# Row maxima of two score groups moved in among the value matmuls of a cross-attention kernel

## The edit

In groups 0 and 1 of every step but the last, one maximum unit, 4g, now stands after the group's four score tiles and ahead of its jobs. The other three stand after the first, second and third value matmul pair of the group. Group 2 keeps its order. VectorE's queue follows: its three later reductions of the group stand behind everything else that it does in the group. The order of the ring changes with it.

```diff
--- before.py
+++ after.py
@@ -85,8 +85,10 @@
 def phase_maxima(n, g):
 
     if n + 1 >= STEPS:
-        return {}
-    return {i: [4 * g + u for u in us] for i, us in ((1, [0]), (2, [1]), (3, [2, 3]))}
+        return {}, {}
+    if g == GROUPS - 1:
+        return {i: [4 * g + u for u in us] for i, us in ((1, [0]), (2, [1]), (3, [2, 3]))}, {}
+    return {3: [4 * g]}, {i: [4 * g + i + 1] for i in range(3)}
 
 
 FIRST = [("LN", 0, 1, 0), ("LN", 0, 1, 1), ("LN", 0, 0, 0), ("LN", 0, 0, 1), ("K", 0, 0), ("Q", 0), ("LN", 0, 2, 0), ("LN", 0, 2, 1),
@@ -132,10 +134,13 @@
         for g in range(GROUPS):
             for i in range(GT):
                 whole(("T", n, GT * g + i))
-                for u in phase_maxima(n, g).get(i, []):
+                for u in phase_maxima(n, g)[0].get(i, []):
                     whole(("MAX", n + 1, u))
             ks = phase_jobs(n, g)
             jobs(ks, ks[0] if g and ks else None)
+            for i in range(GT):
+                for u in phase_maxima(n, g)[1].get(i, []):
+                    whole(("MAX", n + 1, u))
         job(("SUM", n), 0)
     jobs([("WO", STEPS - 1, i) for i in range(2)], None)
     return content, index, turn, bank, count
@@ -467,12 +472,14 @@
                 for g in range(GROUPS):
                     for i in range(GT):
                         scores(n, GT * g + i)
-                        for u in phase_maxima(n, g).get(i, []):
+                        for u in phase_maxima(n, g)[0].get(i, []):
                             maximum(n + 1, u)
                     for k in phase_jobs(n, g):
                         job(k)
                     for i in range(GT):
                         values(n, GT * g + i)
+                        for u in phase_maxima(n, g)[1].get(i, []):
+                            maximum(n + 1, u)
                 job(("SUM", n))
             for i in range(2):
                 job(("WO", STEPS - 1, i))
```

## The computation

```python
x, ctx = inputs                       # (4, 512, 256), (4, 1024, 256), float32
l  = layernorm(x)                     # the queries' rows; the keys' rows are ctx
xn, ln = layernorm(ctx)*gx+bx, layernorm(l)*gl+bl
q  = ln @ Wq * 64**-0.5               # 8 heads of 64
k  = concat(rope(xn @ Wk), ln @ Wk)   # 1024 + 512 keys
v  = concat(xn @ Wv, ln @ Wv)
x  = x + softmax(q @ k.T) @ v @ Wo    # per batch and head
# then the feed-forward part, on the 2048 rows of x, with fake quantisation:
y    = qdq(layernorm(x))
up, gate = qdq(y @ qdq4(Wup).T), qdq(y @ qdq4(Wgate).T)
gate = qdq(gate * qdq16(sigmoid(gate)))
out  = x + qdq(gate * up) @ qdq4(Wdown).T
```

## The kernel as it stood

| | |
|---|---|
| time, median of 3 runs | 979.21 us (977.72 to 980.05) |
| the profiled execution | 978.11 us, span 975.9 us |
| granted TensorE clock, mean | 0.937 of full speed |
| TensorE busy | 820.5 us (84%) |
| VectorE busy | 708.2 us (73%) |
| GpSimd busy | 610.6 us (63%) |
| ScalarE busy | 482.6 us (49%) |

### Its profile

One profiled execution on the slowest core, in us unless ns is written; L12 is line 12 of the kernel. 1 busy time (PEld: TensorE's weight loads), 2 busy tenths in 40 slices (PEclk: granted clock), 3 DMA queues, 4 the chain that ended last, 5 costly groups with the idle time before them and its releaser, 6 DMA issues. The chain is left out here.

```text
span 975.9 us, 12972 instructions
## 1 busy us (share of the span) xinstructions
PE 820.5 (84%) x4756; PEld 532.2 (55%) x4756; DVE 708.2 (73%) x891; ACT 482.6 (49%) x680; POOL 610.6 (63%) x373
## 2 busy tenths in 40 slices
PE   2679989999999979999998899999788669862088
PEld 1456555556655645655655566555544358641078
DVE  4564866985866697667758877888895285599965
ACT  5334455654454645544464635444343244797450
POOL 3538885877778776867886677789596400165400
PEclk9779989999999999999999999999999779995579
DMA  7110000001000000020000003000010000000001
GB/s 261 27 50 12 22 1 23 9 14 54 12 12 12 22 1 22 7 60 12 12 11 12 11 12 87 1 23 11 11 33 2 0 1 1 0 1 0 0 22 65
DMA packets 19388, 23.17 MB, mean 24 GB/s; under 512 B 3584, under 2 KB 13952, under 8 KB 19328
## 3 DMA queue, kind: packets, MB, share of 16 engines
q1 hardware_dynamic: 19328, 22.36, 8.0%
HBM read 11.87 MB, written 2.10 MB: 14 GB/s over the span
## 5 line engine op out<-in xcount | busy, mean ns | idle before, releaser
L664 DVE TENSOR_REDUCE mx<-ring 128x2 f32<-128x1024 f32 x192 | 229.3, 1222 | 124.0 <-PE ring L421 123.4
L823 POOL TENSOR_TENSOR acc<-acc,prob 128x1024 f32<-128x1024 f32 x96 | 230.5, 2401 | 20.5 <-ACT prob L526 8.3
L526 ACT ACTIVATE prob<-ring 128x1024 f32<-128x1024 f32 x128 | 127.8, 1026 | 132.0 <-PE ring L442 131.9
L454 PE MATMUL O<-prob,vals 128*64 128x512 f32 x512 | 119.6, 598 | 0.0
L823 POOL TENSOR_TENSOR acc<-acc,xs 128x1024 f32<-128x1024 f32 x48 | 114.9, 2394 | 7.5 <-POOL acc L823 2.7
L442 PE MATMUL ring<-qh,kh 64*128 64x512 f32 x384 | 92.7, 478 | 12.4 <-DVE mx L664 8.8
L421 PE MATMUL ring<-kh,qh 64*128 64x512 f32 x384 | 80.0, 438 | 23.2 <-DVE kh L656 17.7
L808 POOL TENSOR_TENSOR kcos<-kcos,rot 128x512 f32<-128x512 f32 x32 | 42.9, 1341 | 67.9 <-DVE kh L656 67.9
L442 PEld LDWEIGHTS ring<-qh,kh 64*128 64x128 f32 x384 | 37.2, 190 | 82.1 <-issue 39.0
L805 POOL TENSOR_TENSOR rot<-rot,cs 128x512 f32<-128x512 f32 x32 | 42.8, 1337 | 58.8 <-DMA rot<-kraw 58.8
L442 PE MATMUL ring<-qh,kl 64*128 64x512 f32 x384 | 78.5, 404 | 0.0
(11 more groups left out here) (231 smaller groups left out, 1970.5 us busy)
## 6 DMA issues: line engine op xcount, KB each, us to landing
rot<-kraw SPq DMA_DIRECT2D x128, 64.0 KB, 2.0
toks<-in_ctx SPq DMA_DIRECT2D x8, 512.0 KB, 4.6
out<-xs SPq DMA_DIRECT2D x8, 256.0 KB, 2.1
xs<-in_x SPq DMA_DIRECT2D x1, 1536.0 KB, 14.1
vals<-in_L_xattn_Wkv SPq DMA_DIRECT2D x2, 512.0 KB, 7.6
toks<-in_L_ffn_w_gate SPq DMA_DIRECT2D x1, 768.0 KB, 4.8
toks<-in_L_ffn_w_up SPq DMA_DIRECT2D x1, 768.0 KB, 6.4
cs<-in_L_ffn_w_down SPq DMA_DIRECT2D x1, 768.0 KB, 5.8
```

The source lines that it names most:

```text
L454: mm = pe.matmul(O[64 * h:64 * h + 64, :], vals[p // 2][:, kt, p % 2 * 128 + 64 * h:][:, 0:64], prob[t % NP][:, h * 512:(h + 1) * 512], st ...
L526: nc.scalar.activation(prob[t % NP], ring[TURN["T", n, kt] % 3][:, :], ACT.Exp).then_inc(exp_done, 1)
L664: dve.tensor_reduce(mx[:, :, qt, c], M[:, :].rearrange("p (h k) -> p h k", h=2), AX.X, ALU.max).then_inc(max_done, 1)
L823: pool.tensor_tensor(acc[:, :], acc[:, :], prob[t % NP], ALU.add).then_inc(add_done, 2 if kt == KT - 2 else 1)
```

## On the chip

The edit cost 3.9% of the run time.

The changed kernel takes 1016.39 us (median of 4 runs, 1015.93 to 1018.18), beside 978.89 us for the kernel before: a ratio of 1.0387, 95% interval 1.0368 to 1.0405. It is 37.5 us slower; the forecast was 997 us.

A forecast was written before the change was run, and what follows sets the result against it. In attention steps TensorE runs almost without gaps, so its stops count. Losses of 0.9 to 1.6, 0.7 and 0.7 us, less up to 1.4, make about 1.3 us a step, 19 us in 15 steps: 997 us, range 982 to 1012.

The forecast's parts named there:

- the right mechanism: Group 1's first score tile must wait until `ol` is done (302.96) and one reduction more (1.23 us).
- The sum: All terms of an attention step together: about 1.3 us lost a step, 19 us in 15 steps.
- the time from `ol` to group 1's jobs: Group 1: about 5.7 us (3.7 three reductions, 1.8 last two tiles, 0.2 maximum), 0.9 to 1.6 us lost.
- the cost of maxima among the values: Three moved maxima among a group's value matmuls cost TensorE about 0.7 us; counted as loss in group 1.
- Jobs of group 0 sooner: Group 0: jobs, key projection among them, start some 1.4 us sooner; 0.7 us of it GpSimd does not let start sooner.
- The way to a faster kernel: `kh` and `ol` move forward, group 1 loses its gaps: 0.8 us net a step, 967 us; chance of faster 0.11.

## Afterwards

### Why the prediction was right on the side and wrong on the size

The prediction named the right mechanism: a score tile of group 1 takes the ring buffer of a moved maximum, whose reduction stands in VectorE's queue behind the rotated keys (`kh`) and the low part of the attention output (`ol`). The main cause of the measured 37.5 us is that stop, with TensorE's half clock behind it. With group 0 alone changed the kernel took 1004.36 us, 26.8 us over the kernel before; TensorE waited 50.3 us in all for reductions, where it had waited 8.8 before. With those reductions put sooner in VectorE's queue, and TensorE's order left alone, the stops ahead of group 1 fell from 49.6 to 12.5 us and the kernel took 1003.65 us instead of 1016.39. That is 12.7 us back for 37.1 us of stops: 18.0 us came up again around the row sums and 8.5 us ahead of group 2. So taking the stop away shows 12.7 us of it; that it carries group 0's whole 26.8 us is read from the traces' sums by stage and not shown by a run.

The sum was about 1.3 us a step, or 19 us, which with 979.2 gives 998 us and not the 997 that was forecast. Measured over 15 steps it was 2.7 a step (40.1 us from the first score tile of step 0 to that of step 15). Two of its terms failed by their size: the time from `ol` to group 1's jobs, and the cost of maxima among the values. The terms in the step whose rows were read, 44.74 us long before and 48.49 after:

- Jobs of group 0 sooner by up to 1.4 us, of which GpSimd would take back 0.7: held. The scores with their maxima went from 5.97 to 4.15 us. Of these 1.8 us only 0.9 reached VectorE, whose `ol` ended 18.23 us after the step's start before and 17.31 after, as VectorE stood 1.46 us for GpSimd's product for the keys.
- Group 1's jobs start 5.7 us after `ol` is done, 0.9 to 1.6 us later than before: this step failed by its size. It was 7.56 us (315.26 to 322.82), against 4.65 before (302.96 to 307.61), so 2.9 us later. The missing part is TensorE's clock. The forecast had the score tiles at full speed; after a stop of 4.55 us the granted clock was 0.50, pairs of matmuls started 0.43 us apart instead of 0.23, and the four tiles took 6.0 us. With the stop filled by extra matmuls the clock stayed at 1.00, the tiles took 4.2 us, the jobs came 5.74 us after `ol`, as forecast, and the kernel took 1004.78 us, 11.6 us less. Not all of that is part of the 37.5 us, as the kernel before had half clock too: 24 us of it in steps 1 to 14, against 61 in the changed kernel and 7 with the stops filled.
- Three maxima cost 0.7 us among the values: this step failed by its size too. They cost 1.75 us a group (3.65 to 5.40), 26 us in 15 steps. In group 0 that was hidden: with the three in one block its values gave up 10.5 us and the stops behind them grew by 10.1. A value tile alone takes 0.91 us, one with a maximum behind it 1.44, though the maximum's own matmuls start 0.24 us apart; 0.10 us more passes before the maximum and 0.20 after it. Beside scores, a maximum costs no such turn. The Trainium skill, in "TensorEngine Tiling (Array Packing)", section "Key Properties", says that changing the tiling mode drains TensorE, and here values use 128x64 tiles, scores and maxima 64x128; the measured turns agree with it. No run kept the tiling and changed only the number format, which differs as well. With the three maxima in one block a group's values took 4.70 us and the kernel 1010.16 us.
- The move's own worth: in each group the scores gave up 25 to 31 us over 15 steps and the values took 26 us back, so there was almost nothing to set against the stop.

In this step the terms close: 0.9 us sooner, 2.9 more from `ol` to the jobs and 1.75 more in group 1's values are 3.7 us, and the step grew by 3.75; the forecast's terms for it, 0.9 + 0.7 - 0.7, are 0.9.

The way to a faster kernel that the prediction gave was that `kh` and `ol` move forward and group 1 loses its gaps. Its second half was tried with group 1 alone changed: 988.18 us, 10.6 us slower. Its scores did shorten (109.1 to 76.8 us over 15 steps), but the values took 26.1 us, and new waits appeared: 11.5 us ahead of group 2, and 13.1 us for exponentials (3.5 before). That the forecast's 0.7 us a step for group 1's values, 10.5 us in 15 steps, comes near these 10.6 is chance. The two halves add up to the whole (26.8 + 10.6 = 37.4). What exactly holds group 1's share is not settled: with its maxima in one block its values were 9.1 us shorter and the time was 987.77 us, the same within the measurement.

### What to carry to other kernels

A buffer in a ring is free when its reader's queue comes to it, so before moving work past other work, look at what stands ahead of its reader there, and at who takes that buffer next. Price a stop of TensorE with the slow matmuls behind it: here 4.55 us of standing still brought another 1.8 us. And price a small matmul between others of another shape from a row where it stands so, not from a row among its own kind (0.58 us against 0.23).

### What the runs showed of the hardware

- A stop of 4.55 us was followed by about 5 us at half clock (0.50 granted); one of 0.88 us, before 269.84 in the changed kernel, by none. Equal stops were not treated alike: of two of 2.28 and 2.29 us, before 224.03 and 412.02, the first was followed by 1.00 and the second by 0.51 from 414 to 417 us. Extra matmuls in the stop, which compute nothing that is used, kept the clock at 1.00 and made the kernel 11.6 us faster.
- A turn between value matmuls (128x64) and maxima (64x128) and back cost 0.3 us of TensorE.
- VectorE's 64x64 multiplications, 0.25 us in the median, took up to 2.45 us while GpSimd made additions of 2.4 us each; a change in the order of the engines moved their total from 49.9 to 76.8 us with no such instruction more. VectorE's reductions under the same additions kept their 1.2 us.
